# Matmuls of 32 instead of 8 columns in a serial ODE stage

### Which function is being tuned?

```python
def _mlp(y, W1, b1, W2, b2, W3, b3):       # sizes 128 -> 512 -> 512 -> 128
    h = jnp.tanh(y @ W1.T + b1)
    h = jnp.tanh(h @ W2.T + b2)
    return h @ W3.T + b3
def _rk4_step(y, dt, params):
    f = lambda z: _mlp(z, *params)
    k1 = f(y)
    k2 = f(y + dt / 2 * k1)
    k3 = f(y + dt / 2 * k2)
    k4 = f(y + dt * k3)
    return y + dt * (k1 + 2 * k2 + 2 * k3 + k4) / 6
...   # 511 steps, one after the other; every state is an output
```

### Which lines change?

The two parts of an operand now lie 16 columns apart instead of 4. H1 and H2 have 2 x 16 columns per row block, of which 4 and 4 are written in the loop; the others are set to zero once, before the loop. Each matmul streams all 32 columns and writes 32 columns of the PSUM tile; the seed moves to columns 32 to 35, and the reductions read 4 columns at a stride of 16.

```diff
+    WIDE = 16
...
-        H1, H2 = sb("H1", [P, KH, 2, B], F16), sb("H2", [P, KH, 2, B], F16)
+        H1, H2 = sb("H1", [P, KH, 2, WIDE], F16), sb("H2", [P, KH, 2, WIDE], F16)
...
-        terms = lambda x, q: x[:, q[0]:q[-1] + 1, 0:3 * B].rearrange("p m (q b) -> p m b q", b=B)
-        seed = lambda x: x[:, :, 2 * B:3 * B]
+        terms = lambda x, q: x[:, q[0]:q[-1] + 1, 0:3 * WIDE].rearrange("p m (q b) -> p m b q", b=WIDE)[:, :, 0:B, :]
+        seed = lambda x: x[:, :, 2 * WIDE:2 * WIDE + B]
...
-                    ins = pe.matmul(out[:, m, 0:2 * B], W[:, q, k, P * m:P * m + P], H[:, k, :, :].rearrange("p q b -> p (q b)"),
+                    ins = pe.matmul(out[:, m, 0:2 * WIDE], W[:, q, k, P * m:P * m + P], H[:, k, :, :].rearrange("p q b -> p (q b)"),
...
+            for x in (H1, H2):
+                sg.seq(dve, dve.memset(x[:], 0.0), "prep")
...
-                sg.up(dve.tensor_scalar(H[:, q[0]:q[-1] + 1, 0, :], mb(cols(h, q)), HSCALE, None, ALU.mult), f"hi{layer}")
+                sg.up(dve.tensor_scalar(H[:, q[0]:q[-1] + 1, 0, 0:B], mb(cols(h, q)), HSCALE, None, ALU.mult), f"hi{layer}")
...
-                Hq = H[:, q[0]:q[-1] + 1, :, :]
+                Hq = H[:, q[0]:q[-1] + 1, :, 0:B]
```

### Where does the old version spend its time?

How to read it: one execution, slowest core, us unless ns; L and a number is a source line. 1 busy time by engine, 2 the same in 40 slices (tenths; PEclk the granted TensorE clock), 3 DMA queues, 4 the chain that set the end, 5 groups by cost and what they waited for, 6 DMA issues and landing times. The chain is left out here.

```text
span 9043.1 us, 361842 instructions
## 1 busy us (share of the span) xinstructions
PE 5798.0 (64%) x136621; PEld 4855.8 (54%) x136621; DVE 5919.1 (65%) x33160; ACT 2872.0 (32%) x10559; POOL 1257.6 (14%) x5288
## 2 busy tenths in 40 slices
PE   7777466666666666666666666666666666655886
PEld 3333155555555555555555555555555555544675
DVE  5665466666666666666666666666666666545997
ACT  4444122222222222222222222222222222234886
POOL 1000011111111111111111111111111111101001
PEclk9888555555555555555555555555555555567897
DMA  3111000000000000000000000000000000002332
GB/s 117 62 64 46 10 3 3 3 3 4 3 3 3 4 3 3 3 4 3 3 3 4 3 3 3 3 4 3 3 3 4 3 3 3 4 0 88 118 120 88
DMA packets 39796, 183.74 MB, mean 20 GB/s; under 512 B 7107, under 2 KB 20998, under 8 KB 27926
## 3 DMA queue, kind: packets, MB, share of 16 engines
q1 hardware_dynamic: 25638, 92.62, 2.7%
q0 software_dynamic: 12400, 67.68, 2.0%
HBM read 122.66 MB, written 37.62 MB: 18 GB/s over the span
## 5 line engine op out<-in xcount | busy, mean ns | idle before, releaser
L593 PE MATMUL p<-H,W 128*128 128x8 f16 x130816 | 4172.6, 168 | 2540.8 <-DVE H L734 2528.0
L593 PEld LDWEIGHTS p<-H,W 128*128 128x128 f16 x130816 | 3821.3, 104 | 2892.1 <-DVE H L734 2879.0
L734 DVE SCALAR_TENSOR_TENSOR H<-h,H 128x8 f16<-128x8 f32 x10220 | 1502.6, 163 | 279.8
L669 ACT ACTIVATE h<-u 128x8 f32<-128x8 f32 x4088 | 851.8, 208 | 2495.2 <-DVE u L754 2300.5
L664 ACT ACTIVATE h<-r 128x8 f32<-128x8 f32 x4088 | 850.3, 208 | 2477.4 <-DVE r L762 2252.3
L754 DVE TENSOR_REDUCE u<-p 128x8 f32<-128x24 f32 x6132 | 1003.6, 175 | 838.4 <-PE p L593 838.4
L762 DVE TENSOR_REDUCE r<-p 128x8 f32<-128x24 f32 x4088 | 746.8, 183 | 1126.0 <-PE p L593 845.1
L729 DVE TENSOR_SCALAR H<-h 128x8 f16<-128x8 f32 x8176 | 1399.2, 171 | 38.8 <-ACT h L664 20.8
L569 POOL TENSOR_TENSOR twice<-r 128x16 f32<-128x16 f32 x511 | 109.5, 214 | 2931.5 <-DVE r L762 2931.5
L1170 PE MATMUL e_ph<-e_FX,e_W 128*128 128x256 f32 x1656 | 384.7, 396 | 89.4 <-DVE e_FX L1366 89.4
L1170 PEld LDWEIGHTS e_ph<-e_FX,e_W 128*128 128x128 f32 x1656 | 330.0, 200 | 142.5 <-issue 93.8
(11 more groups left out here) (326 smaller groups left out, 4624.9 us busy)
## 6 DMA issues: line engine op xcount, KB each, us to landing
e_W<-w_scaled SPq DMA_DIRECT2D x23, 2304.0 KB, 10.0
e_W<-w_scaled SPq DMA_DIRECT2D x23, 1152.0 KB, 5.2
raw<-in_spline POOLq DMA_DIRECT2D x24, 1024.0 KB, 7.0
w_scaled<-raw POOLq DMA_DIRECT2D x8, 2304.0 KB, 7.8
w_scaled<-raw POOLq DMA_DIRECT2D x8, 1152.0 KB, 10.0
raw<-in_base POOLq DMA_DIRECT2D x24, 128.0 KB, 7.0
raw_s<-in_scaler POOLq DMA_DIRECT2D x24, 128.0 KB, 7.5
rows_in<-zeros POOLq DMA_DIRECT2D x4, 768.0 KB, 16.5
```

The costliest lines, as they stand in the source:

```text
L593: ins = pe.matmul(out[:, m, 0:2 * B], W[:, q, k, P * m:P * m + P], H[:, k, :, :].rearrange("p q b -> p (q b)"), start=fresh[m], stop=(left ...
L669: sg.up(act.activation(cols(h2[:, e, :], q), cols(u2, q), ACT.Tanh, scale=scale), "h2")
L734: sg.up(dve.scalar_tensor_tensor(out=Hq[:, :, 1, :], in0=mb(cols(h, q)), scalar=HSCALE, in1=Hq[:, :, 0, :], op0=ALU.mult, op1=ALU.subtract ...
```

### How fast was the old version?

| what | value |
|---|---|
| median of three runs | 9042.71 us |
| profiled execution, its own time | 9044.94 us |
| its span | 9043.1 us |
| ODE stage's matmuls (L593) | 130,816 of 128x8, mean 168 ns, 4172.6 us busy |
| ODE stage's weight loads (L593) | 130,816, mean 104 ns, 3821.3 us busy |
| TensorE busy over the span | 64% |
| VectorE busy over the span | 65% |
| ScalarE busy over the span | 32% |
| granted TensorE clock, mean of the span | 0.579 of full speed |

### What happened to the run time?

The kernel now needs 0.86% more time.

The kernel after takes 9122.17 us, the median of three runs (9121.78 to 9123.41), where it took 9042.71 us; the ratio is 1.0086 with a 95% interval of 1.0063 to 1.0108. It became slower, by 79.5 us.

The account below looks back on a forecast made before the run. The prediction took the ODE stage's serial chain of 4,088 products, about 1.62 us apart, as the place of the change; a risen clock saving 0.07 us each, 290 us, took 9042.71 us to 8750 us, range 8280 to 9170.

Parts of the forecast that it names:

- that the clock would rise: ODE stage: streaming 53% of a product instead of 13% lifts TensorE's granted clock from 0.50; somewhat likelier than not.
- the warning itself: Batch-attention stretch recorded as wholly busy yet granted 0.50, set against a window-attention stretch with 0.84 granted.
- 0.07 us a product: ODE stage at a risen clock: saving between the halved pace and the shorter tail, 290 us over 4,088 products.
- the pace of the matmuls halved: ODE products at a risen clock: first reduction after 0.56 us instead of 0.73, 0.17 us less, 700 us in all.
- the lower end: ODE products at a risen clock: matmul pace stays, only the tail shrinks, some 0.03 us each, 120 us in all.
- the sum for the halved pace: Start of matmuls to first reduction, bound by H's second half: 0.32 + 8 x 0.0137 + 0.13 = 0.56 us.
- The extra columns were to hide: ODE matmuls: 32 columns last 26.7 ns at 1.2 GHz, just under today's pace, so extra columns hide behind weight loads.
- The end of the last matmul was to grow: ODE chain: only the last matmul lengthens it, by 24 columns or 0.020 us a product.
- the case in which the clock stays low: ODE stage: clock stays at 0.50, each product pays 0.020 us, 82 us in all, giving 9125 us; slower 0.35.

### Why was the prediction wrong?

**The cause of the measured slowdown.** The forecast had TensorE's granted clock rise; it stayed at 0.50, so that only the cost of the change was left. VectorE's reductions wait for the last matmul into a column block, and that matmul now streams 24 more columns at the low clock. This adds 20 ns to each of 4,088 serial products, 82 us, and 79.5 us were measured (9042.71 to 9122.17 us). Two runs show it. With the spaced layout but only the 8 columns with data streamed the kernel took 9044.58 us, against 9044.53 for the kernel before beside it; with 32 columns in all matmuls but the last one into each column block it took 9045.13 us. Stride and layout cost nothing, and the columns of the other 28 matmuls of a product cost nothing either.

**The step that failed: that the clock would rise.** The forecast thought it "somewhat likelier than not" that streaming 32 columns instead of 8 would raise the granted clock, and its 8750 us rest on that. With 32 columns the clock stayed at 0.50 through the whole ODE stage, though TensorE is recorded as 63% busy and waits only 0.60 us between the bursts of two products. It was recorded as 63% busy with 8 columns too, and as 64% with 64 columns, where the clock was 1.00, so the recorded share says little about the clock. The forecast had named the warning itself, a stretch of another stage that is recorded as wholly busy at 0.50, and no row that it used showed a rise in this stage. Two larger changes did raise the clock: with 64 columns a matmul it was 1.00 from the third product on, and with 32 columns and three added matmuls of 256 columns in each gap it was 1.00 from the fourth on. Why 32 columns alone leave it at 0.50 stays open, and whether the added matmuls would raise it with 8 columns was not tried.

**The worth of a risen clock was mis-sized too.** The forecast took 0.07 us a product as likeliest, between 0.17 if the pace of the matmuls halved and 0.03 if only the end of the last one before a reduction got shorter. With the gaps filled and the clock at 1.00 the kernel took 8930.21 us, (9122.17 - 8930.21) / 4,088 = 47 ns a product less than with 32 columns at the low clock, and 28 ns less than the kernel before (9044.53 us). In that run the second and third products, still at the low clock, started 1.63 and 1.64 us before the next one, and the fourth, at the full clock, 1.59 us, so the clock made the gain and not the added matmuls. Against the kernel before, which was the forecast's base, that is the size of the lower end, but by luck, as it came another way. The pace went from 27.5 to 25.6 ns, and as the first reduction waits for the twentieth matmul, this is 19 x 1.9 = 36 ns. What follows the start of that matmul did not shrink: it took 0.73 - 19 x 0.0275 = 0.21 us with 8 columns at the low clock and 0.71 - 19 x 0.0256 = 0.22 us with 32 at the full one, where the sum for the halved pace had 0.13 us. The halved pace had been read from matmuls of 128 columns in float32, eight of which took 1.15 us at the high level and 1.90 at the low one; the short float16 matmuls, each with weights of its own, did not follow them. The Trainium skill, "TensorE: Matmul & The Clock Gate", section "Wait — 56ns, not 53.3ns?", states that start to start never drops below about 25 ns however few columns a matmul has; the trace agrees with 25.6 ns for 32 columns at the full clock. By that floor a risen clock can save at most 2.5 ns for each of those 19 intervals, 0.05 us (an estimate from the page's figure).

**What held.** The extra columns were to hide, all but those of the last matmul: the pace stayed at 27.5 ns. That they hide behind the weight loads, as the forecast has it, fits these, which came every (0.93 - 0.104) / 31 = 26.6 ns, but no run took the loads away. The end of the last matmul was to grow by 0.020 us a product: products came 1.64 us apart instead of 1.62, and the stage grew by 19.6 ns a product. For the case in which the clock stays low the forecast gave 9125 us, and 9122.17 us were measured; it gave a slower kernel a chance of 0.35. The Trainium skill, "TensorE: Matmul & The Clock Gate", section "Single matmul latency", has the latency of one matmul at the low clock grow by 1 / 1.2 ns with each column, which makes 20 ns for 24 (an estimate from the page's formula); the profile's means of one matmul, 168 and 188 ns, agree, and as their ends are modelled, the interval between products is the measurement that confirms it.

### What carries over to other kernels?

Price a change that means to lift TensorE's clock twice: what it costs if the clock stays, and what a full clock is worth at this place; for the short matmuls here, each with its own weights, that was 0.05 us on a product of 32, as their pace hardly depends on the clock. Padding belongs where nobody waits for it: in matmuls that others follow, or in the idle gap, and not in the last one ahead of a wait. The gap filled with matmuls still left TensorE waiting 0.28 us for its operand and got the clock (8930 us), while 64 padded columns got the same clock and made the kernel slower (9330 us).

### What did the runs show of the hardware?

- The granted clock can stay at 0.50 through a stage of 6.8 ms whose bursts of 32 matmuls follow each other with pauses of about 0.6 us; with 8 and with 32 columns a matmul it did, with 64 it rose before the second product ended and stayed near 1.00 (0.99 over 2,000 us).
- A pair of a weight load of 128 x 128 float16 and a short matmul came every 27.5 ns at the low clock, both with 8 and with 32 columns, and every 53 ns with 64; at the full clock it was 25.6 ns with 32 columns and 29.5 ns with 64, although 64 columns are only 26.7 ns of streaming at 2.4 GHz. What sets the 29.5 ns was not tried.
- VectorE's reductions read the PSUM tile at a stride of 16 elements as fast as at 4 (mean of one 182 against 183 ns).
